# Channel statistics of seven convolution pieces moved from VectorE to ScalarE's accumulator

### What does this kernel compute?

```python
y = lax.conv_general_dilated(x, cw, (stride,), 'VALID', dimension_numbers=('NCH', 'OIH', 'NCH'))
y = y + cb[None, :, None]
yg = y.reshape(B, NUM_GROUPS, C // NUM_GROUPS * T)
mu = yg.mean(axis=-1, keepdims=True)
var = yg.var(axis=-1, keepdims=True)
yn = ((yg - mu) * lax.rsqrt(var + EPS)).reshape(B, C, T)
return jax.nn.gelu(yn * gw[None, :, None] + gb[None, :, None])
```

### What does the change do?

Seven pieces per sample are listed in `SUMMED`. ScalarE copies their pad column apart, copies the 125 real columns with a running sum into `accum_out`, and squares the PSUM source in place with a second sum. VectorE skips these pieces, adds up the sums before its last or last but one piece, and folds them with the aggregate of the rest by a fixed share.

```diff
+SUMMED = {1: (8, 24, 40, 56), 2: (12, 28), 3: (12,)}
+PIECE = 8 * COLS
...
-    "dve_step": (14, 39, 0, 23, 16),
+    "dve_step": (15, 48, 0, 23, 16),
...
+                        if r in SUMMED.get(layer, ()):
+                            at_ = SUMMED[layer].index(r)
+                            if at_ == 0:
+                                wait(act, "channel_stats", TOWER, layer - 1, b)
+                            src = src.rearrange("p k (r c) -> p k r c", c=PITCH)
+                            dst = dst.rearrange("p (k r c) -> p k r c", k=2, c=PITCH)
+                            a.activation(dst[:, :, :, COLS], src[:, :, :, COLS], ACT.Identity, scale=1.0 / WSCALE)
+                            src, dst = src[:, :, :, 0:COLS], dst[:, :, :, 0:COLS]
+                            a.activation(dst, src, ACT.Identity, scale=1.0 / WSCALE,
+                                         accum_out=piece_sums[:, 0, at_:at_ + 1])
+                            a.activation(src, src, ACT.Square, scale=1.0 / WSCALE,
+                                         accum_out=piece_sums[:, 1, at_:at_ + 1]).then_inc(S["act_freed"], 1)
+                            continue
...
-                step(v.tensor_tensor(ms[:, 0:1], mv[:, 0:1], channel_par[:, 0, layer:layer + 1], ALU.add))
-                v.scalar_tensor_tensor(out=ms[:, 1:2], in0=ms[:, 0:1], scalar=ms[:, 0:1], in1=mv[:, 1:2],
-                                       op0=ALU.mult, op1=ALU.add).then_inc(S["channel_stats"], 1)
+                if layer not in SUMMED:
+                    step(v.tensor_tensor(ms[:, 0:1], mv[:, 0:1], channel_par[:, 0, layer:layer + 1], ALU.add))
+                    v.scalar_tensor_tensor(out=ms[:, 1:2], in0=ms[:, 0:1], scalar=ms[:, 0:1], in1=mv[:, 1:2],
+                                           op0=ALU.mult, op1=ALU.add).then_inc(S["channel_stats"], 1)
+                    return
+
+                total = COLS * ROWS[layer] - 1
+                share = (total - PIECE * len(SUMMED[layer])) / total
+                v.scalar_tensor_tensor(out=ms[:, 0:1], in0=mv[:, 0:1], scalar=share, in1=summed[:, 2:3], op0=ALU.mult,
+                                       op1=ALU.add)
+                step(v.scalar_tensor_tensor(out=mv[:, 0:1], in0=mv[:, 0:1], scalar=mv[:, 0:1], in1=mv[:, 1:2], op0=ALU.mult,
+                                            op1=ALU.add))
+                step(v.scalar_tensor_tensor(out=mv[:, 1:2], in0=bias_terms[:, 0, layer:layer + 1], scalar=ms[:, 0:1],
+                                            in1=summed[:, 3:4], op0=ALU.mult, op1=ALU.add))
+                v.scalar_tensor_tensor(out=ms[:, 1:2], in0=mv[:, 0:1], scalar=share, in1=mv[:, 1:2], op0=ALU.mult,
+                                       op1=ALU.add).then_inc(S["channel_stats"], 1)
+
+            def sum_of_pieces(layer):
+
+                n = len(SUMMED[layer])
+                count = 1.0 / (COLS * ROWS[layer] - 1)
+                step(v.reduce_sum(summed[:, 0:2], piece_sums[:, :, 0:n], AX.X))
+                v.scalar_tensor_tensor(out=summed[:, 2:3], in0=summed[:, 0:1], scalar=count,
+                                       in1=channel_par[:, 0, layer:layer + 1], op0=ALU.mult, op1=ALU.add)
+                step(v.scalar_tensor_tensor(out=summed[:, 3:4], in0=summed[:, 1:2], scalar=count,
+                                            in1=bias_terms[:, 1, layer:layer + 1], op0=ALU.mult, op1=ALU.subtract))
...
+                        if r in SUMMED.get(layer, ()):
+                            continue
                         wait(dve, "act_freed", TOWER, freed(TOWER, ACT_ENGINE, n), b)
+                        if layer in SUMMED and r == ROWS[layer] - 8 + 4 * (layer > 1):
+                            sum_of_pieces(layer)
```

More of the change, by code:

```diff
@@ L374, in audio_tower @@
         prefer = sb("prefer", [128, EXPERTS])
-        bn = sb("bn", [128, 49, 6])
+        bn = sb("bn", [128, 32, 6])
         mv = sb("mv", [128, 2])
         ms = sb("ms", [128, 2])
+        piece_sums = sb("piece_sums", [128, 2, 4])
+        summed = sb("summed", [128, 4])
+        bias_terms = sb("bias_terms", [128, 2, CONV_LAYERS])
         gm = sb("gm", [128, 2])
@@ L1438, in _ @@
             v.tensor_scalar(bqkv[:, 0, :], bqkv[:, 0, :], SCALE, None, ALU.mult).then_inc(q_bias_scaled, 1)
+            v.tensor_scalar(bias_terms[:, 0, :], channel_par[:, 0, :], 2.0, None, ALU.mult)
+            step(v.tensor_tensor(bias_terms[:, 1, :], channel_par[:, 0, :], channel_par[:, 0, :], ALU.mult))
             for n, (kind, args, who) in enumerate(JOBS[SETUP]):
```

### What did one profiled run look like?

One profiled execution on the slowest core, in us unless ns is written; L12 is line 12 of the kernel. 1 busy time (PEld: TensorE's weight loads), 2 busy tenths in 40 slices (PEclk: granted clock), 3 DMA queues, 4 the chain that ended last, 5 costly groups with the idle time before them and its releaser, 6 DMA issues.

```text
span 1609.8 us, 28304 instructions
## 1 busy us (share of the span) xinstructions
PE 1409.8 (88%) x9687; PEld 967.2 (60%) x9688; DVE 1068.6 (66%) x2491; ACT 778.9 (48%) x1490; POOL 407.7 (25%) x427
## 2 busy tenths in 40 slices
PE   4987799998987799988887799989986899969997
PEld 3443378885433488884343588873433788846665
DVE  5988655657987555568896555659896555664553
ACT  1664356643654456525463556616543666522332
POOL 3000134513000244412000334302000576721222
PEclk7999899997998799998988999988998999979999
DMA  5999022210000122201000223200000543222221
GB/s 136 315 335 291 6 71 71 55 34 31 13 1 0 39 68 51 69 11 42 1 1 1 54 58 75 50 1 30 1 0 1 156 121 86 59 61 55 63 62 31
DMA packets 109549, 104.75 MB, mean 65 GB/s; under 512 B 51772, under 2 KB 99961, under 8 KB 109425
## 3 DMA queue, kind: packets, MB, share of 16 engines
q1 hardware_dynamic: 80210, 54.53, 14.0%
q10 hardware_dynamic: 25744, 39.62, 8.1%
q0 software_dynamic: 3472, 8.97, 1.7%
HBM read 28.78 MB, written 47.40 MB: 47 GB/s over the span
## 4 chain that ended last, share of the span: by engine, by line
PE 47%; DVE 30%; issue 10%; POOL 5%; ACT 5%; DMA 2%; SPq 2%; POOLq 0%; DVEq 0%; ACTq 0%
PE ps L1892 12%; DVE arena L1314 10%; PE ps L1942 7%; PE ps L1872 7%; PE ps L1882 6%; DVE arena L1312 6%; DVE bn L1481 4%; PE ps L1825 4%; PE ps L1986 2%; PE ps L1831 2%; DMA arena<-arena 2%; POOL out L909 1%; SPq L579 1%; ACT arena L1011 1%; ACT arena L963 1%
## 5 line engine op out<-in xcount | busy, mean ns | idle before, releaser
L1942 PE MATMUL ps<-arena,cwt 128*128 128x504 f16 (+2 forms) x1776 | 390.8, 380 | 40.7 <-DVE arena L1312 37.0
L1942 PEld LDWEIGHTS ps<-arena,cwt 128*128 128x128 f16 x1776 | 174.2, 102 | 257.3 <-DVE arena L1312 40.1
L1333 DVE TENSOR_REDUCE nmax<-ps 128x1 f32<-128x128 f32 (+5 forms) x288 | 173.6, 616 | 115.5 <-PE ps L1875 115.5
L1892 PE MATMUL ps<-arena 128*128 128x64 f32 (+2 forms) x2016 | 237.9, 270 | 2.6 <-DVE arena L1341 2.6
L1892 PEld LDWEIGHTS ps<-arena 128*128 128x128 f32 (+2 forms) x2016 | 230.0, 188 | 8.4 <-DVE arena L1341 4.4
L1314 DVE TENSOR_TENSOR arena<-arena 128x1008 f16<-128x1008 f32 (+4 forms) x200 | 227.1, 1135 | 6.9
L989 ACT ACTIVATE arena<-ps,nmax 128x128 f32<-128x128 f32 (+5 forms) x288 | 181.2, 630 | 58.1 <-DVE nmax L1333 55.4
L1341 DVE COPY arena<-ps 128x512 f32<-128x512 f32 (+4 forms) x288 | 152.2, 536 | 70.4 <-PE ps L1882 67.7
L1051 ACT ACTIVATE arena<-ps 128x1008 f32<-128x1008 f32 (+1 forms) x112 | 96.1, 866 | 179.7 <-PE ps L1942 179.7
L1872 PE MATMUL ps<-arena 128*128 128x512 f16 (+6 forms) x780 | 155.1, 311 | 17.9 <-DMA arena<-arena 9.9
L795 POOL TENSOR_TENSOR tmp<-tmp,neg_half 128x1 f32<-128x1 f32 x24 | 13.3, 554 | 546.5 <-DVE tmp L1215 546.5
(11 more groups left out here) (293 smaller groups left out, 2181.5 us busy)
## 6 DMA issues: line engine op xcount, KB each, us to landing
slot_scratch<-empty_slot ACTq DMA_DIRECT2D x1, 38692.5 KB, 130.1
arena<-arena SPq DMA_DIRECT2D x96, 187.5 KB, 2.9
arena<-arena SPq DMA_DIRECT2D x96, 93.8 KB, 2.3
arena<-in_L_ffn_w SPq DMA_DIRECT2D x16, 288.0 KB, 5.9
arena<-in_L_ffn_w SPq DMA_DIRECT2D x8, 576.0 KB, 6.7
arena<-slot_scratch SPq DMA_DIRECT2D x31, 96.5 KB, 1.9
arena<-slot_scratch SPq DMA_DIRECT2D x31, 96.0 KB, 1.9
xa<-in_x POOLq DMA_DIRECT2D x4, 468.8 KB, 4.8
```

Of the source, the lines that this page charges most:

```text
L1333: v.reduce_max(nmax[0:m, k:k + 1], banks_at(("S", p, k))[0:m, 0:128 * i + m], AX.X, negate=True).then_inc(S["smax_done"], 1)
L1892: last = t.matmul(bank_at(BANKS[job][0])[0:m, 0:DH], probt[(STEPS * p + k) % PROBTS][0:kk, c, 0:m], vt[0:kk, c, DH * hh:DH * hh + DH], sta ...
L1942: last = t.matmul(bank(g, k)[:, 0:c * PITCH].rearrange("p (r c) -> p r c", c=PITCH), cwt[layer][:, w, tap, :], parts[x][:, f:f + 2 * c - 1 ...
```

### How long did it take before?

| what | value |
| --- | --- |
| time, median of 3 | 1608.9 us |
| the profiled execution's own time | 1611.56 us |
| its span | 1609.8 us |
| PE busy | 1409.8 us (88%) |
| DVE busy | 1068.6 us (66%) |
| ACT busy | 778.9 us (48%) |
| POOL busy | 407.7 us (25%) |
| chain that ended last, by engine | PE 47%, DVE 30%, issue 10%, POOL 5%, ACT 5% |
| statistics of conv pieces (L1481) | 180 of 631 ns, 103.1 us |
| conv matmuls (L1942) | 1776, 390.8 us busy |
| copies of conv pieces by ScalarE (L1051) | 112 of 866 ns, 96.1 us |

### What happened to the run time?

Change in run time: +0.59%.

The changed kernel took 1620.47 us (median of 7 runs, 1618.13 to 1622.47) against 1612.15 us of the kernel before beside it (7 runs, 1605.02 to 1613.15): ratio 1.0059, 95% interval 1.0042 to 1.0077. It is slower by about 8 us, outside the range that was forecast.

A forecast was written before the change was run, and what follows sets the result against it. Bounds: TensorE in layers 1 and 3, VectorE in layer 2. Per sample, 0.5 us gained, 1.3 gained and 1.3 lost make -0.5 us, times four -2 us: 1607 us, 1600 to 1613 in 8 of 10 cases.

The forecast's parts named there:

- layer 1: Layer 1 convolution: TensorE is nearly full, so removing 4.7 us of VectorE work gives back only 0.5 us per sample.
- layer 2: Layer 2 convolution, VectorE-bound: four fewer statistics save 2.2 us; summing and fold steps cost 1.0 us; net 1.3 us gained per sample.
- layer 3: Layer 3 convolution, TensorE-bound: fewer statistics gain nothing; summing and fold add 0.9 us, late ScalarE 0.4 us; 1.3 us lost.
- sentence for the slower side: Square's table loads (1.28 us each) or PSUM write-back holding slots: 1645 us; slower by over 0.5% given chance 0.05.
- table loads: At summed pieces, if square and Gelu share no function table: two loads per piece, 1.28 us each, about half on the path.
- the three small operations: sum_of_pieces in layer 2, placed after the last copy: about 0.2 us each, 0.6 us against the gain.
- The 0.4 us by which ScalarE was to be late: End of layer 3: the square behind the last copy keeps ScalarE until about 501.5 us, 0.4 us past TensorE's end.

### Why was the prediction wrong?

The forecast was 1607 us, no measurable change, for a gain of 0.5 us in layer 1, a gain of 1.3 us in layer 2 and a loss of 1.3 us in layer 3 per sample. Measured were 1620.47 us against 1612.15 us.

**The main cause: the square holds a PSUM slot that TensorE needs.** In layer 1 a conv piece is often followed by three pieces of layer 0 and then by a conv piece that reuses its slot. The three pieces keep TensorE busy for 1.27 us, of which about 1.1 us are left when ScalarE starts. The copy alone took 1.01 us, so nobody waited. Pad copy, summed copy, square and accumulator reads take 2.18 us, and TensorE stood still at three of the four summed pieces of layer 1: 12 waits, 11.8 us idle, each next piece 1.15 us late. With the four pieces moved to rows that are not followed by three layer 0 pieces and a conv piece (16, 40, 64, 72), all else equal, the waits were gone and the kernel took 1606.5 us. With the slot given back before the square, and the same passes on the same pieces, it took 1612.1 us, with layer 1's statistics left on VectorE 1606.2 us, and with layer 1 alone on ScalarE 1624.5 us.

**Step that failed: layer 1.** The prediction put the square's hold of the slots at nothing and said that in layer 1 TensorE was full (busy 39.00 of 39.3 us), so that the layer could only gain, 0.5 us per sample. It took a full TensorE for a safe one. With no slack on TensorE each of the 12 new waits was lost time, and ScalarE's idle share said nothing of how long a slot may be held. The prediction worked out when copies end in layer 3 and not in layer 1. Its sentence for the slower side did name the square's hold on slots, but beside table loads and with 1645 us, not as a term of the sum. The term is 3 x 1.15 = 3.45 us lost per sample, less what relief of VectorE gives.

**That relief was mis-sized too, since it was read in one sample.** The 39.00 of 39.3 us came from the second sample, whose first conv piece took 6.67 us, in part at 1.2 GHz, so that TensorE came late to the rest and VectorE kept up. From the end of that piece to the end of the layer the kernel before took 51.72 us there, and 51.6 us with the four pieces at the harmless rows: nearly nothing to gain. In the third sample the piece took 3.99 us at full clock, TensorE then waited for VectorE, and the same stretch took 53.37 us; at the harmless rows it took 51.64 us, a gain of 1.7 us. The changed kernel took 54.69 and 55.10 us in these samples, a loss of 3.0 and 1.7 us. Over the four samples that is 10.7 us, and 1.2 us came back because the stretch ahead of it, up to the end of the first conv piece, was shorter by that much in its trace: together the 9.5 us by which layer 1 grew.

**Table loads did not come.** The traces of both kernels have ten table loads, and the square ran in 1.00 us between two Gelus with none. The Trainium skill, page ScalarE: Activation LUTs, section What ACT_TABLE_LOAD costs, puts an ACTIVATE with immediate scale and bias at 186 ns + 0.833 ns per element whatever the function, which is 1.02 us for 1000 elements, and a table load at about 1283 ns. With that the trace agrees: 1.00 us for the square, and 1283 ns for each of the loads that the kernel has elsewhere.

**Layer 2: right in kind, a little small.** VectorE's row of statistics fell from 6.45 us (12) to 4.13 us (8), 2.3 us for the 2.2 us forecast. The fold grew by 0.3 us and the three small operations took 0.4 us. From aggregation to aggregation the layer fell by 7.0 us over four samples, 1.75 us each, against 1.3 us forecast. (This interval holds the longer fold of layer 1 in place of layer 2's own.)

**Layer 3: right in kind, too large.** From aggregation to aggregation it grew by 2.0 us over four samples in one pair of traces and 3.0 us in the other, 0.5 to 0.75 us each; this holds layer 2's longer fold, 0.3 us, in place of its own. Forecast were 1.3 us. Part of the difference is clock: the changed kernel ran layer 3 at full clock in several samples (second sample 20.06 us at 1.00, against 19.61 us at 0.83 before); in the third sample both had 0.83, and it took 20.48 us against 19.94 us. The 0.4 us by which ScalarE was to be late came to about 0.15 us in that sample: its last copy followed the square without a wait, 0.34 us behind the start of TensorE's next matmuls (856.29 and 855.95 us), against 0.19 us before (501.06 and 500.87 us). In the second sample it came to nothing, as the last copy waited 0.66 us for TensorE.

**A step that was not there at all: the attention stage.** Its code is unchanged, yet it took 5.4 to 5.9 us longer in the changed kernel, and 691.6 to 692.1 us in the four kernels that moved, dropped or released pieces, against 687.3 and 688.7 us before. Half of the attention stages of the kernel before had a granted clock of 0.98 and took 170.0 to 171.6 us; none of the changed kernel's had, with 0.96 to 0.97 and 172.5 to 174.0 us. This is read from the traces. It was not isolated, and what in the change moves the clock there stays open.

The sum is then: layer 1 +9.5 us, layer 2 -7.0, layer 3 +2.0, rest of the tower -1.2, attention +5.9, the rest -1.5: +7.7 us (the spans differ by 7.8 us, 1609.8 to 1617.6 us; the rest is rounding). The kernel with the pieces at harmless rows came to 1606.5 us, next to the 1607 us forecast, by luck: larger gains in layers 1 and 2 than forecast met a growth of the attention stages that the forecast did not have.

### What carries over to other kernels?

Before a reader of a PSUM ring gets a second pass, work out for each piece what the producer does until it comes back to that slot. Here 1.27 us of other work, about 1.1 us of it behind ScalarE's start, hid a hold of 1.01 us but not one of 2.18 us, and the choice of rows alone decided between 1606.5 and 1620.5 us. The Trainium skill, page PSUM — Partial Sum Buffer, section Summary: rules for kernel authors, says "Evacuate promptly — 2 MiB is tight"; the 11.8 us of waits here are a case of it. Where the producer is the bound, put such passes on pieces that it comes back to late, or release the slot before the second pass, and move VectorE's work first where its queue ends last, as in layer 2. Look at more than one sample before saying which engine bounds a stage: in layer 1 it was TensorE in one sample and VectorE in another, by the clock of a single piece.

### What did the runs show of the hardware that was not expected?

An accumulated result cost ScalarE an instruction of its own here: 28 reads of 204 ns behind the copies and 28 of 196 ns behind the squares. They do not add their full length, as the next pass starts before the read has ended (square at 406.56 us, read from 406.46 to 406.66 us).

The attention stages, with the same instructions, took between 170.0 and 174.8 us from sample to sample and kernel to kernel, and nearly all of the difference arose in the first 50 us, where stretches at 1.2 GHz stand between full ones (granted clock 0.83 over 10 us, then 1.00). In all kernels with the change or a part of it the four stages together took 3 to 7 us longer than in the two traces of the kernel before, a difference of the same size as the gains that were sought.

The clock of one piece also moved a whole layer: the first conv piece of layer 1, 18 matmuls, took 3.99 us at full clock (granted 1.00) and up to 6.9 us with part of it at 1.2 GHz (6.67 us at a granted 0.59), in the same kernel from sample to sample. Where VectorE bounded the rest of the layer, as in the kernel before, 1.7 of the 2.7 us were hidden (65.6 against 64.5 us for the layer); in the changed kernel, where TensorE bounded it, 2.3 us came through (68.6 against 66.3 us).
